# Softmax denominators: small reciprocals and sums on VectorE, and another order of the attention steps

## What was changed

The denominators: ScalarE no longer accumulates the sums of heads 4 to 7 beside their exponentials; VectorE sums all 8 heads in one instruction, takes the reciprocal of the 8 sums per query, and copies it to the 16 channels of each head. The order: TensorE weights v ahead of the transposes of the probabilities, and turns the denominators behind them in a function of its own; ScalarE does the exponentials of heads 4 to 7 ahead of the copy of the turned probabilities, and that of heads 0 to 3 behind it (in step 0 ahead of it, with the expert's copy between); VectorE normalises the step before ahead of the denominators of this one.

```diff
@@ -171,6 +171,7 @@
         probs = msb("probs", [S, 2, HC * SP1])
         pt = msb("pt", [S, 2, HC, SP1])
         den = msb("den", [S, 2, HC])
+        recip = msb("recip", [S, 2, HC])
         rden = msb("rden", [S, 2, P])
         oden = msb("oden", [P, 2, S])
         mid.close()
@@ -467,17 +468,20 @@
             def weigh(par, step, s):
 
                 c, sample = step % DC, step // DC
-                pe.wait_ge(rden_ready, s + 1)
                 after(pe, on_ready, s)
-                nc.tensor.transpose(psum[:, O_BANK, P:P + S], rden[:, c, :], ident[0:S, 0:S])
                 pe.wait_ge(pt_done, s + 1)
                 for odd in range(2):
                     for j in range(HC // 2):
                         pair = sample * (H // 2) + c * (HC // 2) + j
-                        last = mm(psum[2 * HD * j:2 * HD * (j + 1), O_BANK, 0:S],
-                                  v2[:, par, pair, odd * HD:odd * HD + 2 * HD], pt[:, c, 2 * j + odd, 0:S],
-                                  start=odd == 0, stop=odd == 1)
-                last.then_inc(pv_ready, 1)
+                        mm(psum[2 * HD * j:2 * HD * (j + 1), O_BANK, 0:S],
+                           v2[:, par, pair, odd * HD:odd * HD + 2 * HD], pt[:, c, 2 * j + odd, 0:S],
+                           start=odd == 0, stop=odd == 1)
+
+            def turn_denominators(step, s):
+
+                c = step % DC
+                pe.wait_ge(rden_ready, s + 1)
+                nc.tensor.transpose(psum[:, O_BANK, P:P + S], rden[:, c, :], ident[0:S, 0:S]).then_inc(pv_ready, 1)
 
             def expert(e, mc):
 
@@ -496,12 +500,15 @@
                         if nxt == 0:
                             pe.wait_ge(q_ready, g * DC + 2 * DC)
                         scores(par if nxt else 1 - par, nxt, s + 1)
-                    turn_probs(step, s)
                     if step == EXPERT_STEP:
                         last_bank_free(pe, g, "expert", step, last_group)
                         expert(e, par)
-                    if not (isinstance(g, int) and g == 0 and step == 0):
+                    begun = not (isinstance(g, int) and g == 0 and step == 0)
+                    if begun:
                         weigh(par if step else 1 - par, (step - 1) % STEPS, s - 1)
+                    turn_probs(step, s)
+                    if begun:
+                        turn_denominators((step - 1) % STEPS, s - 1)
                     if not last_group:
                         last_bank_free(pe, g, "proj", step)
                         misc(g + 1, step)
@@ -519,6 +526,7 @@
             group_pairs(pe, group)
             group(GROUPS - 1, 1, E - 1, last_group=True)
             weigh(1, STEPS - 1, GROUPS * STEPS - 1)
+            turn_denominators(STEPS - 1, GROUPS * STEPS - 1)
 
 
 
@@ -696,12 +704,14 @@
                 act.wait_ge(max_done, s + 1)
 
                 after(act, pt_ready, s - 1)
-                after(act, rden_ready, s - 1)
                 for h in range(QUAD):
                     nc.scalar.activation(probs[:, c, (QUAD + h) * SP1:(QUAD + h) * SP1 + S],
                                          psum[0:S, 2 * c + 1, h * SP1:h * SP1 + S], ACT.Exp,
-                                         bias=rowmax[:, c, QUAD + h:QUAD + h + 1],
-                                         accum_out=den[:, c, QUAD + h:QUAD + h + 1])
+                                         bias=rowmax[:, c, QUAD + h:QUAD + h + 1])
+
+            def shifted_exponentials(step, s):
+
+                c = step % DC
                 act.wait_ge(shifted_ready, s + 1)
                 quad = probs[:, c, 0:QUAD * SP1]
                 nc.scalar.activation(quad, quad, ACT.Exp).then_inc(probs_ready, 1)
@@ -719,15 +729,22 @@
             def group(g, par, e, last_group=False):
                 for step in range(STEPS):
                     s = g * STEPS + step
-                    turned_probs(step, s)
-                    if not (last_group and step == STEPS - 1):
+                    ahead = not (last_group and step == STEPS - 1)
+                    if ahead:
                         exponentials((step + 1) % STEPS, s + 1)
-                    if step == 0 and not (last_group or isinstance(g, int) and g == 0):
-
-                        after(act, proj_ready, g * STEPS + (3 * DC))
-                        copy(xg_hi[:], group_columns(g + 1)).then_inc(xs_hi, 1)
                     if step == EXPERT_STEP:
+                        if ahead:
+                            shifted_exponentials((step + 1) % STEPS, s + 1)
+                        if not (last_group or isinstance(g, int) and g == 0):
+
+                            after(act, proj_ready, g * STEPS + (3 * DC))
+                            copy(xg_hi[:], group_columns(g + 1)).then_inc(xs_hi, 1)
                         expert(g, e, par)
+                        turned_probs(step, s)
+                    else:
+                        turned_probs(step, s)
+                        if ahead:
+                            shifted_exponentials((step + 1) % STEPS, s + 1)
                     if not last_group:
                         misc(g + 1, 1 - par, step)
 
@@ -742,6 +759,7 @@
                     copy(xg_hi[:], group_columns(1)).then_inc(xs_hi, 1)
                 misc(0, 0, step)
             exponentials(0, 0)
+            shifted_exponentials(0, 0)
             group(0, 0, 0)
             group_pairs(act, group)
             group(GROUPS - 1, 1, E - 1, last_group=True)
@@ -1032,14 +1050,17 @@
 
                 c = step % DC
                 dve.wait_ge(probs_ready, s + 1)
-                nc.vector.tensor_reduce(out=den[:, c, 0:QUAD], in_=probs[:, c, 0:QUAD * SP1].rearrange(
+                nc.vector.tensor_reduce(out=den[:, c, :], in_=probs[:, c, :].rearrange(
                     "p (h k) -> p h k", k=SP1)[:, :, 0:S], op=ALU.add, axis=AX_X).then_inc(den_ready, 1)
                 dve.wait_ge(den_ready, s + 1)
 
+                nc.vector.reciprocal(recip[:, c, :], den[:, c, :]).then_inc(recip_ready, 1)
+                dve.wait_ge(recip_ready, s + 1)
+
                 after(dve, pv_ready, s - 1)
-                nc.vector.reciprocal(rden[:, c, :].rearrange("p (h d) -> p h d", d=HD),
-                                     den[:, c, :].rearrange("p (h o) -> p h o", o=1).to_broadcast([S, HC, HD])
-                                     ).then_inc(rden_ready, 1)
+                nc.vector.tensor_copy(rden[:, c, :].rearrange("p (h d) -> p h d", d=HD),
+                                      recip[:, c, :].rearrange("p (h o) -> p h o", o=1).to_broadcast([S, HC, HD])
+                                      ).then_inc(rden_ready, 1)
 
             def normalise(step, s, sample):
 
@@ -1065,10 +1086,10 @@
                         tt(out=xg_lo[:], in0=group_columns(g + 1), in1=xg_hi[:], op=ALU.subtract).then_inc(xs_lo, 1)
                     if step == EXPERT_STEP:
                         expert(g, e, par)
+                    if not (isinstance(g, int) and g == 0 and step == 0):
+
+                        normalise((step - 1) % STEPS, s - 1, g * GS + (step - 1) // 2)
                     denominators(step, s)
-                    if not (isinstance(g, int) and g == 0 and step == 0):
-
-                        normalise((step - 1) % STEPS, s - 1, g * GS + (step - 1) // 2)
                     if not last_group:
                         misc(g + 1, 1 - par, step)
```

More of the change, by code:

```diff
@@ L117, in fusion_block @@
         probs_ready, pt_ready, pt_done = sem("probs_ready"), sem("pt_ready"), sem("pt_done")
-        den_ready, rden_ready = sem("den_ready"), sem("rden_ready")
+        den_ready, recip_ready, rden_ready = sem("den_ready"), sem("recip_ready"), sem("rden_ready")
         pv_ready, dt_done, on_ready = sem("pv_ready"), sem("dt_done"), sem("on_ready")
@@ L1067, in group @@
                         expert(g, e, par)
-                    denominators(step, s)
                     if not (isinstance(g, int) and g == 0 and step == 0):
                         normalise((step - 1) % STEPS, s - 1, g * GS + (step - 1) // 2)
+                    denominators(step, s)
                     if not last_group:
```

## What the kernel has to compute

```python
# b = 64 samples, s = 69 tokens, H = 16 heads of HD = 16 channels
h = concatenate([class_token_and_patches(x), txt], axis=1)      # [64, 69, 256]
xn = layernorm(h)
Q, K, V = (heads(xn @ W.T) for W in (W_Q, W_K, W_V))            # [b, H, s, HD]
attn = einsum('bhqd,bhkd->bhqk', Q, K) / sqrt(HD)
attn = where(causal, attn + slope[h] * min(k - q, 0), -inf)
attn = softmax(attn, axis=-1)
out = einsum('bhqk,bhkd->bhqd', attn, V)
h = h + out.reshape(b, s, 256) @ W_O.T
h = h + sum_e gates[:, e] * ((layernorm(h) @ w_in[e].T) @ w_out[e].T)   # 8 experts, top 2
```

## Where the time went without the edit

| | |
|---|---|
| time, median of 3 runs | 864.68 us (861.92 to 874.96) |
| profiled execution | 857.1 us, span 855.3 us |
| granted TensorE clock, mean | 0.958 |
| busy, whole span | PE 789.7 us (92%), DVE 675.8 (79%), ACT 528.9 (62%), POOL 501.8 (59%) |
| busy from 200 to 560 us (attention) | PE 344.52 us, DVE 301.57, ACT 261.53, POOL 217.72 |
| chain that ended last | PE 52%, DVE 20%, issue 13%, ACT 9% |
| L1040 wide reciprocal on VectorE | 128 times, 949 ns each |
| L1035 sum of four heads on VectorE | 100 times in 200 to 560 us, 426 ns each |
| L701 exponentials on ScalarE | 512 times, 309 ns each, and 512 accumulator reads, 197 ns each |

### Profiler output for the unedited kernel

The page is one execution under the profiler, slowest core; times in us unless marked ns, Lnnn a source line. Parts: engine busy times, 40 slices in busy tenths (PEclk is TensorE's granted clock), DMA queues, the critical chain, the costliest instruction groups (busy, mean ns, idle before and its releaser), DMA issues.

```text
span 855.3 us, 22493 instructions
## 1 busy us (share of the span) xinstructions
PE 789.7 (92%) x6911; PEld 653.8 (76%) x6911; DVE 675.8 (79%) x1814; ACT 528.9 (62%) x1929; POOL 501.8 (59%) x527
## 2 busy tenths in 40 slices
PE   5899589999999999999999999987999999999997
PEld 4777578888888888888888888775777777777774
DVE  2678378888898889888988898875889888888894
ACT  3653367867687777677777877652555555555553
POOL 1535165756575557556655665621777676777776
PEclk9997699999999999999999999956999999999999
DMA  9620002002002001020020020000000000000000
GB/s 303 256 74 0 0 2 89 14 2 98 0 0 98 0 19 79 0 98 0 0 98 0 0 98 0 1 1 1 14 18 18 18 18 17 16 19 18 18 18 22
DMA packets 13663, 33.09 MB, mean 39 GB/s; under 512 B 2159, under 2 KB 8818, under 8 KB 11581
## 3 DMA queue, kind: packets, MB, share of 16 engines
q1 hardware_dynamic: 13632, 32.70, 11.3%
HBM read 28.17 MB, written 4.52 MB: 38 GB/s over the span
## 4 chain that ended last, share of the span: by engine, by line
PE 52%; DVE 20%; issue 13%; ACT 9%; SPq 2%; DVEq 1%; POOL 1%; DMA 1%; ACTq 0%; POOLq 0%
PE psum L360 11%; PE psum L463 9%; PE psum L361 8%; PE psum L362 8%; PE psum L486 7%; ACT probs L701 4%; PE psum L477 4%; PE psum L450 3%; DVE normed L967 2%; DVE gtmp L1142 2%; PE psum L472 1%; DVE stats L938 1%; ACT probs L707 1%; DVE hid L1155 1%; DVE gtmp L1140 1%
## 5 line engine op out<-in xcount | busy, mean ns | idle before, releaser
L859 POOL TENSOR_TENSOR kbd_hi<-kt_hi,head_mask 128x560 fp32r<-128x560 f32 x128 | 144.1, 1126 | 185.2 <-PE psum L362 176.5
L701 ACT ACTIVATE probs<-psum,rowmax 69x69 f32<-69x69 f32 x512 | 153.4, 309 | 9.9 <-DVE rowmax L1022 9.2
L859 POOL TENSOR_TENSOR kbd_lo<-kt_lo,head_mask 128x560 fp32r<-128x560 f32 x128 | 143.8, 1123 | 0.0
L613 ACT ACTIVATE pt<-psum 69x552 f32<-69x552 f32 x128 | 80.2, 627 | 79.7 <-PE psum L463 79.7
L1040 DVE RECIPROCAL rden<-den 69x128 f32<-69x128 f32 x128 | 121.5, 949 | 5.6
L782 ACT ACTIVATE scaled<-psum,gtmp 128x256 f32<-128x256 f32 (+1 forms) x210 | 88.0, 471 | 58.6 <-DVE gtmp L1146 39.1
L360 PE MATMUL psum<-me_hi,x_h 128*128 128x512 f32 (+1 forms) x280 | 119.4, 427 | 0.1
L362 PE MATMUL psum<-me_lo,x_h 128*128 128x512 f32 (+1 forms) x280 | 110.7, 395 | 0.0
L361 PE MATMUL psum<-me_hi,x_l 128*128 128x512 f32 (+1 forms) x280 | 110.6, 395 | 0.0
L701 ACT ACTIVATION_READ_ACCUMULATOR probs<-psum,rowmax 69x1 f32 x512 | 101.1, 197 | 0.0
L360 PE MATMUL psum<-kbd_hi,qt_hi 128*69 128x280 f32 x256 | 100.0, 390 | 0.0
(11 more groups left out here) (114 smaller groups left out, 1981.5 us busy)
## 6 DMA issues: line engine op xcount, KB each, us to landing
win_s<-in_w_in SPq DMA_DIRECT2D x8, 1024.0 KB, 4.9
wout_s<-in_w_out SPq DMA_DIRECT2D x8, 1024.0 KB, 6.9
xs<-in_x_t SPq DMA_DIRECT2D x9, 768.0 KB, 7.7
out<-hid SPq DMA_DIRECT2D x69, 64.0 KB, 1.9
hid<-in_base SPq DMA_DIRECT2D x1, 1792.0 KB, 12.5
win_s<-in_w_patch SPq DMA_DIRECT2D x1, 768.0 KB
raw_qkv<-in_w_qkv SPq DMA_DIRECT2D x1, 768.0 KB, 8.3
hid<-in_base SPq DMA_DIRECT2D x1, 256.0 KB, 8.2
```

The costliest lines, as they stand in the source:

```text
L613: return nc.scalar.activation(dst, src, ACT.Copy, scale=scale)
L701: nc.scalar.activation(probs[:, c, (QUAD + h) * SP1:(QUAD + h) * SP1 + S], psum[0:S, 2 * c + 1, h * SP1:h * SP1 + S], ACT.Exp, bias=rowmax ...
L859: last = nc.gpsimd.tensor_tensor(out=dst[:, c], in0=k, in1=mask, op=ALU.mult)
```

## Forecast, written ahead of the run

VectorE was taken to pace q and k steps, TensorE nearly level. Denominators 1.1 us and order 0.5 us a group, 1.6 us x 16 = 25 us off 864.7, gave 840 us, range 827 to 859.

## Timing with the edit

The kernel now needs 3.0% more time.

The changed kernel took 887.07 us (886.46 to 895.92), the kernel before 863.3 us beside it: ratio 1.0298, 95% interval 1.0227 to 1.0368. It became 3% slower. Times are medians of all executions and ratios leave the slow ones out: beside the first four experiments the kernel before took 863.5 us without them and 866.34 us with them, and of the ten executions of the changed kernel with the denominators first one took 1187.87 us at a mean granted clock of 0.559.

What follows compares the result with a forecast made beforehand.

Steps and rivals of the forecast that it cites:

- a copy of 128 columns: VectorE's denominators, each attention step: spreading the reciprocals was estimated at 0.2 us, within about 1.1 us replacing 1.37 us.
- What bounds the kernel: VectorE in the q and k steps, TensorE close behind.: Attention part: VectorE paces q and k steps at 3.32 us without a rest; TensorE repeats its transposes after 2.92 us.
- The new denominators save 0.2 to 0.25 us a step.: VectorE, each attention step: about 1.1 us replaces 1.37 us, with one more hand-over; counted as 1.1 us per group.
- The sum of eight heads: VectorE's denominators: at most the 0.73 us of the maximum over as many elements.
- the small reciprocal: VectorE's denominators: about the 0.164 us of another small reciprocal.
- the steps for which almost nothing was counted: Attention steps other than those with q or k and those with the short transposes of v: almost no gain claimed.
- The new order brings 0.5 us a group and otherwise slack.: Expert step: moved transposes fill part of a 0.8 us wait, 0.5 us counted; ScalarE's and the weighting's changes give slack.
- The wait for the low half of the expert's product: Expert step: 12.2 us in all or 0.8 us a group, to be filled by moved transposes; 0.5 us of it counted.
- The way to the other side: normalising waits for denominators that TensorE turns late.: VectorE waits 0.3 us in each of 128 steps, eating the gain and adding 13 us: 878 us; chance of slower 0.11.

Runs made afterwards that it cites:

- the first four experiments: New order with old denominators, 881.28 us; old order with new denominators, 844.44 us; changed kernel with reciprocals spread by a sum, 849.89 us; old order with that sum, 842.86 us.

## Looking back

### Why the prediction was wrong

The forecast was 840 us, about 25 us faster; the change made the kernel 24 us slower, 887 us. The main cause: the new order puts VectorE's copy of the reciprocals to 128 channels, L1061, into the time in which GpSimd spreads the keys by head (instructions of 1.12 us), and a copy that begins there does not finish before that instruction has. It takes 0.222 us alone and 0.56 us in the mean, up to 1.17 us; 77 of 128 copies took more than 0.3 us, and all of these began in a key spreading and ended about 0.08 us behind its end. With that copy replaced by a VectorE sum over an axis of length one, and nothing else altered, the changed kernel took 849.9 us. The sum took 0.281 to 0.284 us each time, although 77 of 128 began under a key spreading. So the held copy costs 34 us by the groups below and 37 us by the times, which is more than the whole loss. The step of the prediction that failed is the term "a copy of 128 columns", an estimate of 0.2 us without a row behind it: right for a copy by itself (0.222 us), and blind to what another engine does at the same time; in the changed kernel the term measured 0.561 us in the mean.

The Trainium skill, page "SBUF — State Buffer", section "Who interferes with whom", states that VectorE and GpSimd share one pair of SBUF ports, that a copy can enter the mode of VectorE that takes this pair, that whichever of the two is issued first holds it for its whole instruction while the other blocks, and that a tensor_reduce never contends on trn2. The trace agrees where GpSimd was first (0.92 us for the copy at 342.80, which starts 0.29 us behind the start of a key spreading) and for the sum (281 to 284 ns in all 128). Where the copy was first, a full block of GpSimd is not what the trace shows: 13 key spreadings that start 0.03 us behind a copy took 1.17 us in place of 1.12, although the copy had 0.19 us still to run.

Point by point:

- *What bounds the kernel: VectorE in the q and k steps, TensorE close behind.* Right, and it fits that the held copy costs its full length: 36 us less VectorE time in that instruction gave 37 us of kernel time.
- *The new denominators save 0.2 to 0.25 us a step.* Right by themselves. The sum of eight heads took 0.714 us (forecast at most 0.73), the small reciprocal 0.20 (0.164), the copy 0.222 when free (0.2). With the denominators alone, in the old order, the kernel took 844.4 us, and a q or k step 3.11 to 3.13 us in place of 3.3. Only where the gain lies was misjudged: the steps for which almost nothing was counted gained too (the expert step 0.29 us, the two v steps 0.22 and 0.11), and a group 1.47 us in place of 1.1. So the forecast 840 us is nearly the time of half of the change, and that is partly luck, since it counts 0.5 us a group for the order, which brought none.
- *The new order brings 0.5 us a group and otherwise slack.* Wrong. With the order alone the kernel took 881.3 us against 863.5 to 866.3 for the kernel before beside it. Waits appeared in two places; an experiment bears on the first alone. First, ScalarE now does the exponentials ahead of the copy of the turned probabilities, and so stands idle until the row maximum comes (107.5 us in all with the order alone and 162 us in the changed kernel, against 9.2 before); the copy of k then comes last, and VectorE waits for it. The ring of row maximum 0.75, exponentials 1.19, copy 0.51, exponential 0.33, copy of k 0.40, hand-over 0.04 and low half 0.36 gives 3.58 us, and the q and k steps took 3.57. With the copy of the turned probabilities put first again, the k steps fell to 3.26 us and the kernel took 865.6 us. Second, the transposes that filled TensorE's time ahead of the expert's matmuls are gone from there, and the expert waits for ScalarE's copy of v, which frees the single PSUM bank for expert and projection results: 18.0 us in the changed kernel and none in the kernel before. The wait for the low half of the expert's product did fall, from 12.2 to 2.7 us, and the new one is larger than that gain. What it costs in time is not shown: the expert step took 7.04 us in the changed kernel against 7.06 before, and 7.21 us where the denominators stood first and that wait was 6.5 us in all. In the changed kernel, whose exponentials have no accumulator reads, the ring is shorter, 3.2 us. There the order costs little: 28.29 against 27.87 us a group with the sum in both, 7 us in 16 groups.
- *The way to the other side: normalising waits for denominators that TensorE turns late.* It gave 878 us, and the side was right, but not the mechanism: VectorE waited for TensorE's turned denominators 7 times in 128 steps, 4.3 us in all, where the forecast asked for 0.3 us in each step.

Why the copy collides in the new order and not in the old: normalising stands ahead of the denominators now, 0.5 us of work, so the copy starts 2.6 us behind the row maximum in place of 2.1. GpSimd's next key spreading waits only for TensorE's scores (197.3 of the 204.7 us that GpSimd is idle ahead of it), and TensorE, which needs less than VectorE in a q or k step, draws ahead: the key spreading starts 2.96, 2.65 and 2.34 us behind the row maximum in steps 1, 2 and 3 of one group. The first two copies are ahead of it, the second by 0.04 us alone, and the third is caught. A copy at 2.1 us would be ahead in all three. From there on the copies stay caught: in a group the mean copy takes 0.22, 0.22, 0.29, 0.93, 0.86 and 0.91 us from step 0 to 5. That does not need a held copy ahead of them, since with the sum in its place, which is never held, the key spreading still starts 2.34, 2.26, 2.61, 2.32 and 2.24 us behind the row maximum in steps 3 to 7, and the sum at 2.6 us. With the denominators alone put ahead of normalising again, and the copy kept, every copy took 0.22 to 0.29 us and the kernel 855.2 us; its key spreadings start 2.6 to 3.2 us behind the row maximum in steps 1 to 7.

The sum by groups: from 29.03 to 30.41 us a group, 16 x (30.41 - 29.03) = 22 us slower, against 24 measured. It divides into the new denominators without a held copy (27.87 - 29.03, -19 us with the sum), the order (28.29 - 27.87, +7 us) and the held copy (30.41 - 28.29, +34 us).

### What to carry to other kernels

Before a reciprocal or another one-input instruction of VectorE becomes an SBUF-to-SBUF copy, look at what GpSimd does at that time: the cost showed here in the copy's own duration, as a wide spread between its shortest and its longest, and not as a wait. A term that is right alone must be tried at the place where the new order puts it; here 0.5 us in one engine's list decided between 855 and 887 us. And an engine with slack still needs its short work ahead of its long wait: moved behind the wait, the copy of the turned probabilities made ScalarE part of the ring that set the k step with the old denominators (3.57 us, and 3.26 with that copy put first again).

### What the runs showed of the hardware

- A copy that began during a key spreading ended 0.08 us or more behind its end, in every kernel with the copy, so one that began in its last 0.14 us lost nothing. Of the copies that began in the last 0.04 to 0.21 us (34 in the old order with the new denominators, 45 in the changed kernel with the denominators first), those up to 0.15 us ahead of the end took 0.222 to 0.228 us, and the four that began 0.17 to 0.21 us ahead of it took 0.25 to 0.29 us.
- Other instructions of VectorE were not held. In the changed kernel 46 copies of the turned denominators out of PSUM began under a key spreading and took 0.215 to 0.231 us, as the other 82 did; 74 small reciprocals took 0.20 us, as the others did. In the kernel before, all 128 wide reciprocals took 0.948 to 0.951 us, and 78 of them began under a key spreading.
- The copy to 128 columns took 222 ns and the sum over an axis of length one to the same columns 282 ns. The sum was the better choice beside GpSimd, and level where the copy was free (842.9 against 844.4 us in the old order).
- The four exponentials of 69 columns take 1.19 us from the first to the next instruction with their accumulator reads, and 0.82 us without.
